# Moving the loads of the sorted groups' stored data from SP to ACT, and reading the row numbers of four sorted groups at once

## The chip, the cores and the metric

The kernel runs on one core of one Trainium2 chip. The metric is device time in microseconds (us) of a whole execution, lower is better; three executions of the kernel before gave a median of 6792.2 us. A few words used below: PE is the matrix engine (PEld its weight loads), DVE the vector engine, ACT the scalar engine, POOL the GpSimd engine and SP the sync engine. SP computes nothing: it issues DMAs (transfers between the chip's large memory and the on-chip buffers) and waits. "SPq" and "ACTq" mark what an engine's queue issues. Each engine works through its own list of instructions in order and waits on semaphores for the others.

## The reference

```python
x: (6250, 128); src, dst: 200000 edges, sorted by dst; edge_attr: (200000, 16)
for l in range(3):                                   # graph layers
    h = relu(concat([x[src], edge_attr]) @ W1[l] + b1[l]) @ W2[l] + b2[l]
    aggr = segment_sum(h, dst) / max(count, 1)
    x = x @ Wself[l] + bself[l] + aggr
x = layernorm(x0 + x)
# attention over the same edges
q, k, v = x @ Wq + bq, x @ Wk + bk, x @ Wv + bv
e = (k[src] * q[dst]).sum(-1) * tau
h = segment_softmax(e, dst) applied to v[src], summed by dst
out = layernorm(x + h)
```

## The kernel before, in words

The edges are cut into 392 groups of 512. In each of the three layers a message pass (`message_pass(layer)`) goes over all groups, and a short node update follows it; the attention over the same edges is the last large stage. 224 of the groups are "sorted" ones (S): their edges have been sorted by source once, so the node rows that they need lie close together, and are read as four windows of 128 consecutive rows of `x_parts` each. 168 are "natural" ones (N): POOL gathers their node rows by index, four indirect DMAs per group (`gather`, L1162).

One domain is 28 groups (units) in the order of `PATTERN`, "NSNSNSS" four times over, so 16 S and 12 N; a pass is 14 domains. `all_steps` writes the order of every engine out by hand: a few units before the loop, a loop over 13 domains whose body is 28 steps, and the last domain written out with constants. Each engine takes a unit at its own distance from step u:

- PE at step u makes the terms of unit u+2 (`s_terms`, L1294 and L1296: stored data times weights, plus one-hot rows times windows; or `n_terms`, L1281), then adds the messages of unit u-2 into the sums (`scatter`, L1324 for S, L1311 for N).
- ACT at step u makes the first part of unit u+1 (`first_part`, L1213, which waits for the scatter of unit u-3), then the second part of unit u (`second_part`, L1218), then copies the gather index of unit u+10 (L1178), which lets POOL gather for that unit.
- DVE at step u adds gathered rows to the terms of unit u+1 if it is N (L1357), then takes `rest` of unit u (L1379), the third part of unit u-1 (L1370), and accumulates (L1391; L1399 once per domain). At the head of the loop body it reads 13 numbers into registers (`load_bases`).

In the first pass, SP stores what the sorted and natural groups have built from the edge attributes (`s_stream`, `n_stream`), since it is the same in every layer. In the second and third pass SP loads it back. At step u (`load_later`) SP does three things if the unit is of that kind: `load_windows` of S unit u+8 (reads four row numbers from the buffer `block_row` into registers, then issues four window DMAs of 96 KB, L1112); the stored data of S unit u+6 (one DMA of 328 KB, L1140); or the stored data of N unit u+6 (one of 128 KB, L1143). There are four slots for windows and for the sorted groups' stored data, three for the natural groups'. The load of an S unit's stored data into its slot waits for the scatter of the S unit four S units earlier, which is seven units earlier, as each seven units hold four S:

```python
hold(sp, sums_made, LEAD + U0 + v.earlier(4) + 1)
sp.dma_start(streamS[:, v.slot, :], s_stream[bass.ds(v.k, 1), :, :]...)
```

`hold` is a semaphore wait followed by one increment of a counter that nobody waits for.

Of the kernel before, what the change touches and what calls it, by code (L numbers as in the profile page):

```python
# [15 lines left out]
N_NODES, N_EDGES, D, DE, N_LAYERS = 6250, 200000, 128, 16, 3  # L16
TILES = 4
# [18 lines left out]
S_GROUPS = S_EDGES // GROUP  # L36
# [9 lines left out]
LEAD = 32  # L46
# [17 lines left out]
def gnn_attention(nc, x, src, dst, edge_attr, W1, b1, W2, b2, Wself, bself, Wq, bq, Wk, bk, Wv, bv, out):  # L64
    ctx = ExitStack()
    with ctx:
        def sb(name, shape, dt=fp32):
            return ctx.enter_context(nc.sbuf_tensor(name, shape, dt))
# [4 lines left out]
        def sem(name):  # L73
            return ctx.enter_context(nc.semaphore(name))
# [16 lines left out]
        s_stream = nc.dram_tensor("s_stream", (S_GROUPS, P, STREAM), bf16, kind="Internal").ap()  # L91
# [17 lines left out]
        block_row = sb("block_row", [1, S_GROUPS * TILES], i32)  # L109
# [42 lines left out]
        streamS = work[:, :].bitcast(bf16)[:, stream_at:stream_at + 4 * STREAM].rearrange("p (s w) -> p s w", s=4)  # L152
# [136 lines left out]
        def hold(engine, semaphore, value):  # L289

            engine.wait_ge(semaphore, value)
            engine.sem_inc(s_tick, 1)  # L292
# [496 lines left out]
        s_stream_moved = [sem(f"s_stream_moved{n}") for n in range(4)]  # L789
# [17 lines left out]
        sums_made = sem("sums_made")  # L807
# [253 lines left out]
        def all_steps(engine, step, ahead, behind, begin=None):  # L1061
            for u in range(-ahead, behind):
                step(0, u)
            with engine.Fori(0, DOMAINS - 1) as it:
                if begin is not None:
                    begin(it)
                for u in range(behind, UNITS + behind):
                    step(it, u)
            if begin is not None:
                begin(DOMAINS - 1)  # L1070
            for u in range(behind, UNITS + behind):
                step(DOMAINS - 1, u)
# [6 lines left out]
        def message_pass(layer):  # L1079
            first_layer = layer == 0  # L1080
            N0, S0, U0 = layer * N_GROUPS, layer * S_GROUPS, layer * TOTAL
# [10 lines left out]
            with nc.Block() as block:  # L1092
                @block.sync
                def _(sp):
                    def store_stream(v):
                        if v.is_s():
                            hold(sp, place_onehot_made, v.k + 1)
                            hold(sp, stack_copied, v.at + 1)
                            sp.dma_start(s_stream[bass.ds(v.k, 1), :, :].rearrange("a p w -> (a p) w"), streamS[:, v.slot, :]).then_inc(s_stream_moved[v.slot], 16)
                        elif v.is_n():  # L1100
                            hold(sp, stack_copied, v.at + 1)
                            sp.dma_start(n_stream[bass.ds(v.k, 1), :, :].rearrange("a p w -> (a p) w"),
                                         stkN[:, v.place % 3, :, :].rearrange("p j f -> p (j f)")).then_inc(n_stream_moved[v.place % 3], 16)

                    rows = [nc.sync.alloc_register(f"row{layer}_{j}") for j in range(TILES)]

                    def load_windows(v):
                        nc.sync.load(rows, block_row[0:1, bass.ds(v.k * TILES, TILES)])
                        firsts = [nc.sync.snap(r, min_val=0, max_val=N_NODES - 1) for r in rows]
                        hold(sp, s_terms_made, LEAD + S0 + v.k - 3)  # L1110
                        for j in range(TILES):
                            sp.dma_start(window[:, v.slot, j, :, :].rearrange("p k f -> p (k f)"), x_parts[bass.ds(firsts[j], P), :]).then_inc(s_windows_in[v.slot], 16)  # L1112

                    def load_first(v):
                        if v.is_s():
                            hold(sp, source_onehot_made, LEAD + v.k - 1)
                            lane, half = v.it * (S_PER // 2) + v.place // 2, v.place % 2
                            sp.dma_start(srel[:, v.bank, :], srel_rows[bass.ds(lane, 1), half * GROUP:(half + 1) * GROUP].to_broadcast([P, GROUP])).then_inc(s_sources_in[v.bank], 16)
                            load_windows(v)
                        elif v.is_n():  # L1120
                            hold(sp, stack_rows_made, LEAD + v.earlier(N_SLOTS) + 1)
                            edges = GROUP
                            start = (v.k + S_GROUPS) * GROUP
                            if isinstance(v.k, int) and v.k >= N_GROUPS - 2:
                                edges = (REST, GROUP)[v.k - (N_GROUPS - 2)]
                                start = (start, N_EDGES - GROUP)[v.k - (N_GROUPS - 2)]
                            sp.dma_start(attr[0:edges // TILES, v.slot, :], edge_attr[bass.ds(start, edges), :].rearrange("(p j) k -> p (j k)", j=TILES)).then_inc(n_attributes_in[v.slot], 16)

                    def step_first(it, u):
                        load_first(Unit(it, u + 5))  # L1130
                        store_stream(Unit(it, u))

                    def load_later(it, u):
                        v = Unit(it, u + 8)
                        if v.is_s():
                            load_windows(v)
                        v = Unit(it, u + 6)
                        if v.is_s():
                            hold(sp, sums_made, LEAD + U0 + v.earlier(4) + 1)
                            sp.dma_start(streamS[:, v.slot, :], s_stream[bass.ds(v.k, 1), :, :].rearrange("a p w -> (a p) w")).then_inc(s_stream_moved[v.slot], 16)  # L1140
                        elif v.is_n():
                            hold(sp, n_terms_made, LEAD + N0 + v.k - 2)
                            sp.dma_start(stkN[:, v.place % 3, :, :].rearrange("p j f -> p (j f)"),  # L1143
                                         n_stream[bass.ds(v.k, 1), :, :].rearrange("a p w -> (a p) w")).then_inc(n_stream_moved[v.place % 3], 16)

                    if first_layer:
                        all_steps(sp, step_first, 5, 1)
                        for s in range(4):
                            sp.wait_ge(s_stream_moved[s], (S_GROUPS // 4 + 1) * 16)
                        for s in range(3):  # L1150
                            sp.wait_ge(n_stream_moved[s], (N_GROUPS // 3 + 1) * 16)
                    else:
                        all_steps(sp, load_later, 8, 1)

                @block.gpsimd
                def _(pool):
# [18 lines left out]
                def _(act):  # L1175
# [4 lines left out]
                    def copy_s_index(v):  # L1180
                        hold(act, stack_rows_made, LEAD + v.earlier(4) + 1)
                        nc.scalar.activation(idxS[v.slot][:, :], eidxT[:, bass.ds(v.k, 1), :].rearrange("p a j -> p (a j)"), ACT.Copy).then_inc(s_index_copied, 1)

                    def copy_index(it, u):
                        v = Unit(it, u + 10)
                        if v.is_n():
                            copy_n_index(v)
                        v = Unit(it, u + 6)
                        if v.is_s() and first_layer:
                            copy_s_index(v)  # L1190

                    def stack_part(v, k):
                        rows = srow[:, v.u % 2, :, 3 * k * DE:3 * (k + 1) * DE].rearrange("p j (m f) -> p j m f", m=3)
# [38 lines left out]
                    def step(it, u):  # L1232
                        v = Unit(it, u + 2)
                        if v.on and first_layer:
                            stack_copy(v)
                        v = Unit(it, u + 1)
                        if v.on:
                            first_part(v)
                        ahead = Unit(it, u + 3)
                        if ahead.on and first_layer:  # L1240
                            stack_part(ahead, 0)
                        v = Unit(it, u)
                        if v.on:
                            second_part(v)
                        if ahead.on and first_layer:
                            stack_part(ahead, 1)
                        copy_index(it, u)

                    for u in range(0, 6):
                        if Unit(0, u).is_s() and first_layer:  # L1250
                            copy_s_index(Unit(0, u))
# [3 lines left out]
                    for u in range(-3, 0):  # L1255
                        v = Unit(0, u + 2)
# [867 lines left out]
```

## Time and profile before

| | us |
|---|---|
| median of three runs | 6792.2 (6791.8 to 6795.73) |
| the profiled execution | 6793.06, its span 6791.4 |
| first message pass | about 300 to 2400 |
| second message pass, first gather to last sum | 2537.4 to 3505.8 |
| third message pass, first gather to last sum | 3608.8 to 4578.3 |
| attention over the edges | about 4700 to 6720 |
| busy over the span: PE, DVE, ACT, POOL | 4740.1 (70%), 4105.5 (60%), 2745.0 (40%), 4647.4 (68%) |

A shares-of-the-span view mixes stages with different limits, so the stages are to be read one by one. Issuing instructions of SP, ACT and POOL's queues are not counted as busy: an engine that only issues shows up in the timeline alone. The chain that ended last holds only the last stage (1% of the span), and says nothing on the message passes.

### The profile page before, as it was taken

The page shows a single profiled execution, that of the slowest core. Times are in us where ns is not written, and L with a number is a line of the kernel's source. Part 1 is how long each engine was busy: PE and PEld are TensorE (multiplying, and loading weights), DVE is VectorE, ACT ScalarE, POOL GpSimd, SP SyncE. Part 2 cuts the span into 40 slices and gives each one's busy share as a digit, 9 for nine tenths or more (in the row PEclk, how much of TensorE's full clock was granted, in tenths as well). Part 3 has the DMA queues.
Part 4 walks back from the last instruction along what each step waited for, and adds up shares of the span by engine and source line. Part 5 has one row for each costly group of instructions (what it writes and reads, how often), then busy time and mean ns, then how long its engine had stood idle before and what let it go on. Part 6 is the DMA issues. An engine that isn't in the chain of part 4 may idle for free. (4 is left out here: it accounts for less than half of the span.)

```text
span 6791.4 us, 178129 instructions
## 1 busy us (share of the span) xinstructions
PE 4740.1 (70%) x50910; PEld 3853.4 (57%) x50911; DVE 4105.5 (60%) x11937; ACT 2745.0 (40%) x7334; POOL 4647.4 (68%) x4681
## 2 busy tenths in 40 slices
PE   2056666566666647777775777775999998999996
PEld 2044444444444425555554555553778777777775
DVE  4655655555565566666664666666555555555556
ACT  2044444444444424444443444442333333333333
POOL 3177777777777747777756777762777777777773
PEclk6577777777777769999987999997555555555555
DMA  5145545455554428888866888873444444444444
GB/s 177 34 130 132 137 130 136 131 132 132 137 136 132 131 79 240 242 237 244 236 175 199 242 238 241 238 224 101 130 130 130 130 130 130 130 130 130 130 130 109
DMA packets 856092, 1066.83 MB, mean 157 GB/s; under 512 B 168056, under 2 KB 681639, under 8 KB 854648
## 3 DMA queue, kind: packets, MB, share of 16 engines
q1 hardware_dynamic: 677820, 637.62, 31.2%
q0 software_dynamic: 174032, 421.85, 24.4%
q8 instruction: 173, 2.83, 0.2%
q14 instruction: 375, 3.07, 0.1%
q10 hardware_dynamic: 3692, 1.45, 0.1%
HBM read 911.62 MB, written 145.98 MB: 156 GB/s over the span
## 5 line engine op out<-in xcount | busy, mean ns | idle before, releaser
L1162 POOL DMA_INDIRECT work<-gather_rows,idx x2016 | 2074.6, 1029 | 746.2 <-issue 576.8
L1724 POOL DMA_INDIRECT work<-kv_rows,idx x1568 | 1497.7, 955 | 515.1 <-issue 452.6
L1167 POOL DMA_INDIRECT extg<-ext_rows,idxS x896 | 889.8, 993 | 290.2 <-issue 271.1
L1798 PE MATMUL psB<-nodeT,shared 128*128 x3136 | 707.9, 388 | 38.3 <-ACT shared L1739 28.4
L1798 PEld LDWEIGHTS psB<-nodeT,shared 128*128 128x128 f32 x3136 | 659.7, 311 | 129.8 <-issue 127.9
L1324 PE MATMUL psG<-work,shared 128*128 128x272 fp8e4 x4032 | 637.7, 318 | 0.0
L1324 PE MATMUL psG<-work,maxB 128*128 128x272 fp8e4 x4032 | 627.1, 315 | 1.2 <-DVE maxB L1370 1.2
L1294 PE MATMUL psC<-wst,work 128*128 128x128 bf16 x1344 | 320.3, 238 | 390.6 <-DMA work<-s_stream 177.6
L1294 PE MATMUL psD<-wst,work 128*128 128x128 bf16 x1344 | 308.0, 229 | 379.1 <-DMA work<-s_stream 167.8
L1324 PEld LDWEIGHTS psG<-work,shared 128*128 128x128 bf16 x4032 | 439.4, 111 | 125.9
L1324 PEld LDWEIGHTS psG<-work,maxB 128*128 128x128 bf16 x4032 | 434.8, 110 | 125.2 <-issue 1.4
L1230 ACT ACTIVATE work<-psH 128x512 bf16<-128x512 bf16 x392 | 234.0, 597 | 599.3 <-PE psH L1271 568.5
L1218 ACT ACTIVATE shared<-work 128x512 bf16<-128x512 f32 x588 | 366.0, 622 | 236.8 <-DVE work L1379 235.4
L1218 ACT ACTIVATE maxB<-work 128x512 bf16<-128x512 f32 x588 | 366.3, 623 | 230.0 <-DVE work L1379 228.1
L1735 ACT ACTIVATE shared<-psA 128x256 f32<-128x256 f32 x392 | 150.1, 383 | 674.2 <-PE psA L1791 674.2
L1370 DVE TENSOR_TENSOR maxB<-work,maxB 128x512 bf16<-128x512 f32 x588 | 401.6, 683 | 0.3
L1370 DVE TENSOR_TENSOR shared<-work,shared 128x512 bf16<-128x512 f32 x588 | 401.4, 683 | 0.0
L1271 PE MATMUL psH<-ident_h,srow 128*128 128x128 bf16 x1568 | 189.3, 257 | 303.4 <-DVE srow L1419 303.1
L1296 PE MATMUL psC<-maxB,work 128*128 128x128 bf16 x4032 | 399.8, 241 | 0.0
L1294 PEld LDWEIGHTS psC<-wst,work 128*128 128x128 bf16 x1344 | 143.0, 106 | 450.8 <-issue 450.4
L1294 PEld LDWEIGHTS psD<-wst,work 128*128 128x128 bf16 x1344 | 137.0, 102 | 456.9 <-issue 456.0
L1409 DVE TENSOR_SCALAR work<-iotaD,extg 128x272 fp8e4<-128x272 f16 x896 | 288.5, 383 | 170.1 <-DMA extg<-ext_rows,idxS 169.5
(307 smaller groups left out, 11101.4 us busy)
## 6 DMA issues: line engine op xcount, KB each, us to landing
maxB<-x_parts SPq DMA_DIRECT2D x2688, 96.0 KB
work<-s_stream SPq DMA_DIRECT2D x448, 328.0 KB
s_stream<-work SPq DMA_DIRECT2D x224, 328.0 KB
work<-n_stream SPq DMA_DIRECT2D x336, 128.0 KB
work<-gather_rows,idx POOLq DMA_INDIRECT x2016
work<-srel_rows SPq DMA_DIRECT2D x224, 128.0 KB
work<-kv_rows,idx POOLq DMA_INDIRECT x1568
n_stream<-work SPq DMA_DIRECT2D x168, 128.0 KB
```

Of the source, the lines that this page charges most:

```text
L1162: nc.gpsimd.indirect_dma_start(msg[:, v.slot, j, :], None, gather_rows[0:N_NODES, :], bass.IndirectOffsetOnAxis(ap=idx[v.slot][:, j:j + 1] ...
L1167: nc.gpsimd.indirect_dma_start(extg[:, v.slot, j, :], None, ext_rows[:, :], bass.IndirectOffsetOnAxis(ap=idxS[v.slot][:, j:j + 1], axis=0) ...
L1218: nc.scalar.activation(parts_of(v)[:, 1, :, :], rest, ACT.Copy).then_inc(message_part1, 1)
L1230: nc.scalar.activation(out_rows, psH[:, 0:GROUP // 2].bitcast(bf16).rearrange("p (j f) -> p j f", j=TILES), ACT.Copy).then_inc(stack_copie ...
L1271: last = nc.tensor.transpose(psH[:, 0:GROUP // 2].bitcast(bf16)[:, j * P:(j + 1) * P], srow[:, v.u % 2, j, :], ident_h[:, :])
L1294: nc.tensor.matmul(total, stkS[:, v.slot, j, :], wst[:, layer, :], start=True, stop=False)
L1296: last = nc.tensor.matmul(total, ohs[:, v.slot, j, :], window[:, v.slot, j, k, :], start=False, stop=(k == 2))
L1324: last = nc.tensor.matmul(psG[:, 0:DWIN], whole[:, k, j, :], ohd[:, v.slot, j, :], start=(begins and k + j == 0), stop=(ends and k == 2 an ...
L1370: nc.vector.tensor_tensor(part(v, 2), rest_of(v), part(v, 1), ALU.subtract).then_inc(message_parts, 1)
L1409: last = nc.vector.tensor_scalar(ohd[:, v.slot, j, :], iotaD[:, :], extg[:, v.slot, j, DE:EXT], None, ALU.is_equal, saturate=False)
L1724: nc.gpsimd.indirect_dma_start(kv[:, u, j, :], None, kv_rows[0:N_NODES, :], bass.IndirectOffsetOnAxis(ap=idx[u][:, j:j + 1], axis=0)).then ...
L1798: last = nc.tensor.matmul(psB[:, j * WIN:(j + 1) * WIN], keysT[:, j * P:(j + 1) * P], nodeT[:, bass.ds(base, WIN)], start=True, stop=True)
```

## The change

ACT instead of SP issues the loads of the sorted groups' stored data in the second and third pass, for unit u+5 at the end of its step u (before: SP, unit u+6), behind the same wait for the scatter seven units earlier. The first five units' loads stand at the head of ACT's list. SP reads the row numbers of four sorted groups (16 numbers) with one load into 16 registers at every fourth sorted group, in all three passes, instead of 4 numbers for each group. At the head of each loop body the numbers read before are forgotten, which comes out even, as a domain has 16 sorted groups.

```diff
-                    rows = [nc.sync.alloc_register(f"row{layer}_{j}") for j in range(TILES)]
+                    rows = [nc.sync.alloc_register(f"row{layer}_{j}") for j in range(4 * TILES)]
+                    first_rows = []
+
+                    def forget_rows(it):
+                        first_rows.clear()
 
                     def load_windows(v):
-                        nc.sync.load(rows, block_row[0:1, bass.ds(v.k * TILES, TILES)])
-                        firsts = [nc.sync.snap(r, min_val=0, max_val=N_NODES - 1) for r in rows]
+                        if not first_rows:
+                            groups = min(4, S_GROUPS - v.k) if isinstance(v.k, int) else 4
+                            nc.sync.load(rows[0:groups * TILES], block_row[0:1, bass.ds(v.k * TILES, groups * TILES)])
+                            first_rows[:] = [nc.sync.snap(r, min_val=0, max_val=N_NODES - 1) for r in rows[0:groups * TILES]]
+                        firsts = [first_rows.pop(0) for _ in range(TILES)]
                         hold(sp, s_terms_made, LEAD + S0 + v.k - 3)
...
                         v = Unit(it, u + 6)
-                        if v.is_s():
-                            hold(sp, sums_made, LEAD + U0 + v.earlier(4) + 1)
-                            sp.dma_start(streamS[:, v.slot, :], s_stream[bass.ds(v.k, 1), :, :].rearrange("a p w -> (a p) w")).then_inc(s_stream_moved[v.slot], 16)
-                        elif v.is_n():
+                        if v.is_n():
...
-                        all_steps(sp, load_later, 8, 1)
+                        all_steps(sp, load_later, 8, 1, forget_rows)
...
+                    def load_s_data(v):
+                        if v.is_s() and not first_layer:
+                            hold(act, sums_made, LEAD + U0 + v.earlier(4) + 1)
+                            act.dma_start(streamS[:, v.slot, :], s_stream[bass.ds(v.k, 1), :, :].rearrange("a p w -> (a p) w")).then_inc(s_stream_moved[v.slot], 16)
...
                         copy_index(it, u)
-
+                        load_s_data(Unit(it, u + 5))
+
+                    for u in range(0, 5):
+                        load_s_data(Unit(0, u))
```

## Rows read from the trace of the kernel before

**Rows 1.** Busy time of one stretch of the second pass (PE, PEld, DVE, ACT, POOL, then TensorE clock, DMA share, GB/s)

```profile
2600.00:3400.00 800.00, 564.92 (x7438) 465.45 (x7435) 551.74 (x1083) 381.09 (x790) 579.73 (x565) 0.97 0.82 239
```

**Rows 2.** Groups of POOL's instructions, in 400 to 2300 us, then in 2600 to 3400

```profile
L1167 POOL DMA_INDIRECT extg<-ext_rows,idxS x821 | 814.1, 992 | 267.3 <-issue 248.5 <-ACT idxS L1182 18.8
L1162 POOL DMA_INDIRECT work<-gather_rows,idx x616 | 631.9, 1026 | 187.8 <-issue 183.8 <-ACT idxS L1182 4.0
...
L1162 POOL DMA_INDIRECT work<-gather_rows,idx x565 | 581.2, 1029 | 220.6 <-issue 157.5 <-ACT idx L1178 63.0
```

**Rows 3.** Waits of SP's queue between 2560 and 3420 us (total, times, longest)

```profile
SPq L292 <- PE psG L1324: 9.6, 11, 1.7
```

**Rows 4.** Timeline of SP: four neighbours in the loop body, then its head (start, us)

```profile
2902.98 1.89 SPq L1112 DMA_DIRECT2D maxB<-x_parts  x4
2905.23 0.33 SPq L1140 DMA_DIRECT2D work<-s_stream  x1
2905.92 0.33 SPq L1143 DMA_DIRECT2D work<-n_stream  x1
2907.10 1.89 SPq L1112 DMA_DIRECT2D maxB<-x_parts  x4
...
3033.28 0.33 SPq L1140 DMA_DIRECT2D work<-s_stream  x1
3037.53 0.34 SPq L1143 DMA_DIRECT2D work<-n_stream  x1
```

**Rows 5.** Waits of PE between 2560 and 3420 us, the two longest in total

```profile
PE psD L1294 <- DMA work<-s_stream: 81.2, 74, 2.5
PE psC L1294 <- DMA work<-s_stream: 75.9, 50, 3.5
```

**Rows 6.** DVE's sum once per domain: second pass, its last, the third pass's last (ns; first and last start)

```profile
L1399 DVE TENSOR_TENSOR acc<-acc,psG x13: 436/439/440, 2620.3 to 3444.0; 128x272 f32 x13
...
L1399 DVE TENSOR_TENSOR acc<-acc,psG x1: 439/439/439, 3505.4 to 3505.4; 128x272 f32 x1
...
L1399 DVE TENSOR_TENSOR acc<-acc,psG x1: 439/439/439, 4577.9 to 4577.9; 128x272 f32 x1
```

**Rows 7.** POOL's gathers of the second pass with their idle time, then of the third

```profile
L1162 POOL DMA_INDIRECT work<-gather_rows,idx x672: 946/952/1471, 2537.4 to 3482.9; - x168
...
  ACT idx L1178: 73.3, 69
...
L1162 POOL DMA_INDIRECT work<-gather_rows,idx x672: 946/952/1471, 3608.8 to 4556.7; - x168
```

**Rows 8.** Timeline: issue of stored data and the terms that wait for it, twice

```profile
2703.99 0.33 SPq L1140 DMA_DIRECT2D work<-s_stream  x1
...
2707.88 0.22 PE L1294 MATMUL psD<-wst,work 128*128 128x128 bf16 x1 [0.96 <-DMA work<-s_stream]
...
3292.35 0.33 SPq L1140 DMA_DIRECT2D work<-s_stream  x1
...
3296.92 0.22 PE L1294 MATMUL psD<-wst,work 128*128 128x128 bf16 x1 [0.75 <-DMA work<-s_stream]
```

**Rows 9.** Timeline of PE: the scatter of an S unit, and of an N unit

```profile
2910.47 1.55 PE L1324 MATMUL psG<-work,shared 128*128 128x272 fp8e4 x12
...
3059.98 0.46 PE L1311 MATMUL psE<-onehot,shared 128*128 128x32 bf16 x12
```

**Rows 10.** Timeline of DVE at the head of a loop body

```profile
2966.64 0.69 DVE L1357 TENSOR_TENSOR work<-psA,work 128x512 f32<-128x512 f32 x1 [2.13 <-issue]
```

**Rows 11.** Timeline of ACT's queue at the kernel's start

```profile
0.86 0.43 ACTq L483 DMA_DIRECT2D acc<-in_src  x1
```

**Rows 12.** Timeline: a gather and the addition that waits for it; the pass's last addition

```profile
2541.30 0.95 POOL L1162 DMA_INDIRECT work<-gather_rows,idx  x1 [0.31 <-issue]
...
2545.01 0.69 DVE L1357 TENSOR_TENSOR work<-psA,work 128x512 f32<-128x512 f32 x1 [28.78 <-DMA work<-gather_rows,idx]
...
3495.87 0.69 DVE L1357 TENSOR_TENSOR work<-psB,work 128x512 f32<-128x512 f32 x1 [1.75 <-PE psB L1281]
```

More of the change, by code:

```diff
@@ L1146, in _ @@
                     if first_layer:
-                        all_steps(sp, step_first, 5, 1)
+                        all_steps(sp, step_first, 5, 1, forget_rows)
                         for s in range(4):
```

## The prediction

> **What bounds the kernel now.** The change touches only the message passes, so I read the profile by stage. First the busy times by windows. In the second pass no engine is full: PE 565, DVE 552, ACT 381, POOL 580 of 800 us, and the DMA engines 82% [rows 1]. So either a chain through several engines or an engine whose work is not counted as busy sets the pace.
>
> Next, POOL's groups. In the first pass POOL's 1437 gathers take 1446 us and stand 455 us idle before them, of which only 23 are a wait for ACT: 1901 of 1900 us are filled [rows 2]. The first pass is bound by POOL's gathers (112 per domain), and nothing in the change touches those. In the second pass POOL has only 48 gathers per domain, and stands waiting for ACT's index copies as well [rows 2], so there something else is slower.
>
> Then PE's waits: the largest are for the stored data, 157 us of a stretch of 860 [rows 5]. Who makes it late? SP's own waits in that stretch are 9.6 us in total [rows 3], so SP is nearly never held up, and its timeline shows it issuing without pause [rows 4]. The reader is to see the price of each piece there: four windows 1.89 us; a gap of 0.36 before a load of stored data; that load 0.33; a gap of 0.36 and 0.33 for the natural groups' load; and a gap of 0.85 before the next windows, in which the row numbers are read. At the head of the loop body SP stands 3.92 us (3033.61 to 3037.53).
>
> For a domain: 16 x (1.89 + 0.85) = 43.8; 28 loads x 0.69 = 19.3; the head 3.92 - 0.36 = 3.6; together 66.7 us. The domains follow each other at (3444.0 - 2620.3) / 12 = 68.6 us [rows 6]. SP is 97% full: **SP's issuing bounds the second and third pass**. One more row bears on this: the last domain, where SP works with constants, takes 3505.4 - 3444.0 = 61.4 us [rows 6].
>
> **The change part by part.**
>
> *Moved off SP.* 16 loads of stored data per domain at 0.33 + 0.36 = 0.69 us [rows 4] are 11.0 us. *Row numbers.* The gap before windows is 0.85 against 0.36 for a plain wait, so reading four numbers costs 0.49 us. Twelve of sixteen reads go: 5.9 us, if a read of 16 costs what one of 4 does. No row has a read of 16 on SP. Below: 0.49. Above: DVE's head of the body, which reads 13 numbers, stands 2.13 us in all [rows 10]; scaled to 16 that is 2.6 us. I take 1.5, between the two. SP's domain becomes 16 x (1.89 + 0.36) + 12 x 0.69 + 3.6 + 4 x 1.5 = 53.9 us (50 to 58 by the two ends). Even the upper end is far under what comes next, so SP goes off the path, and its head stop too: windows are asked for six to seven units ahead and natural data about five, some 11 us, against 3.9.
>
> *Added to ACT.* 16 issues per domain. In the loop I bound one by SP's 0.33 + 0.36 = 0.69 from below and, with the 0.43 of ACT's issues at the start [rows 11], 0.8 from above: 11 to 13 us. ACT is busy 381 of 800 us, 33 of 68.6 per domain, so 46 of 64: room enough. The added wait is for scatter u-2, and the next instruction behind it, `first_part` of unit u+2, waits for that very scatter already. What is delayed is that first part, the DVE work behind it, and the index copy of the next step, by 0.7 to 0.8 us; nothing is held for a new reason. The first part's path to the next scatter (0.8 for the issue, then ACT 0.6, DVE 0.7 and 0.7, for N another 1.0, some 3.8) runs beside the transfer below (4.4), so it is hidden by it; without that cover it would cost 16 x 0.8 = 13 us a domain.
>
> *First pass.* Only SP's reads change, and POOL is full: 0. At the head of each later pass ACT issues two loads (units 1 and 3) before its first index copies: 2 x 0.45, so 0.9 us later, per pass.
>
> **What is late next.** Two candidates.
>
> (a) *POOL.* 1.029 us for a gather and 157.5 / 506 = 0.31 for the unavoidable pause (506 is the number of such pauses in the same stretch): 1.34 us [rows 2], 48 of them 64.3 us per domain.
>
> (b) *The slot loop.* The load for unit x+7 may go only after scatter x, and scatter x+3 stands behind terms x+7 on PE. In seven units (S at 1, 3, 5, 6) the longest path holds two such hops. A hop: 0.1 for the wait, 0.36, the transfer, four terms x 0.22 = 0.9 [rows 8], scatter 1.55 [rows 9]. From issue to terms the two pairs shown are 3.9 and 4.6; they are the first and last waited-for pair of a stretch of 600 us with 140 loads, whose mean is 4.4. Twice (0.46 + 4.4 + 0.9 + 1.55) plus 0.6 for the natural units' pieces between (0.46 [rows 9], rest estimated) is 15.2 us for seven, 60.9 for 28. That this is the 61.4 of the last domain, where SP was light, speaks for the loop. With ACT's dearer issue (+0.1, eight times) and DVE's stop at the body's head (2.1 [rows 10]) it is 63.8.
>
> So POOL at 64.3 is next, the slot loop close under it. Two processes this close rub: I add stops of 10 us a pass, where POOL waits on ACT's index copies (73.3 us in 69 pauses now, 52 more than 69 plain ones [rows 7]).
>
> **The sum.** Second pass: first to last gather 945.5 us now [rows 7]; then 671 x 1.34 + 10 = 909. From the last gather's start to the end of the last sum, 22.9 us now; with POOL last, 0.95 + 2.8 for the landing (2542.25 to 2545.01) + 9.9 from the last addition to the end [rows 12] = 13.7. Saved: 36.5 + 9.2 = 45.7. Third pass: 947.9 - 909 = 38.9 and 21.6 - 13.7 = 7.9: 46.8. Less 1.8 for the heads: 90.7 us. The profiled execution took 6793.1, so 6702; the median stands 0.9 lower: **6701 us**, 1.3% faster.
>
> **A rule of the Trainium skill against it.** Rows 4 show issuing at 0.69 us a load filling SP, so taking it away must help. The Trainium skill (DMA: Bandwidth & Descriptors, "Issuing engines are not separate DMA queues") says that DMAs issued from different engines run on the same 16 engines, and that a second issuer saves only issue time, usually small beside the transfer. By that rule the time would stay at about 6792; here the saved issue time is itself the bound, by the row. The same page ("Queues, rings and completion order") has each DMA engine take turns between the queues; by that the stored data, no longer behind 384 KB of windows in one queue, would land about 0.3 us sooner (an estimate), which leaves POOL the bound and the sum as it is.
>
> **The rivals.**
>
> 1. *The slot loop binds instead of POOL.* The DMA engines go from 82% [rows 1] to 82 x 68.6 / 64.3 = 87%, and transfers may take longer. A domain grows by 8 us for each us of transfer: at 4.8 us it is 67.0, which saves 1.6 x 13 x 2 = 42 us: about 6750. For it: 63.8 is only 0.5 under POOL. Against: the stored data leaves the windows' queue. Chance 0.17.
>
> 2. *Slower.* The same loop, at its own break-even: 63.8 + 8 x 0.6 = 68.6, so a transfer of 5.0 us. Beyond it the kernel loses; at 5.4 us a domain takes 71.8, and 3.2 x 26 = 83 us are added: 6875. What would do it is that SP, now ahead, keeps the DMA engines filled with windows in front of a load that cannot be asked for earlier, because of its slot. For it: the longest waits are 3.5 us already [rows 5]. Against: the last domain, where SP was light, ran at 61.4. Chance 0.07.
>
> 3. *No change.* SP was not the bound, or the issue time is given back elsewhere: the skill's rule, as a mechanism: ACT's 0.8 us per issue lands on the path after all. Over a domain that is 13 us, and 4.3 of them would use up the step from 68.6 to 64.3. It would need the first part's path to be the longest in a third of the cases; ACT's 419 idle us of 800 [rows 1] and the slot loop's longer path speak against it. 6792, chance 0.06.
>
> My forecast has 0.70.
>
> **How the numbers follow.** The remaining 0.70 is POOL-bound, from 6680 (no rubbing, 20 less) to 6720. Rivals 1 and 3 lie above. The range 6675 to 6765 holds the forecast and most of rival 1, and leaves out rivals 2 and 3 and the tails. A change under 0.2% (14 us) can't be told from none. Faster by over 0.2%: 0.70 + 0.16 = 0.86; within: rival 3 and the rest of rival 1, 0.07; slower: 0.07.
>
> **What would show it.** SP's timeline without the stored data's loads, with pauses, and waits of tens of us. POOL nearly without waits for ACT in the second and third pass; domains of 64.3 to 65.3 us; the last gather nearer to the pass's end, 14 us instead of 23. A first pass and an attention as long as now. ACT's queue with 448 loads. If PE's waits for stored data stay above 100 us and POOL keeps waiting for ACT, rival 1 or 2 holds; if SP still has no waits, the bound was misread.

## The result, and the profile after

Six executions of the changed kernel gave a median of 6690.7 us (6671.8 to 6703.7), six of the kernel before 6797.7 us. The ratio is 0.9843, 95% interval 0.9825 to 0.986: 1.6% faster, well clear of noise. The forecast was 6701 in a range of 6675 to 6765. The profiled execution has a span of 6690.6 us against 6791.4.

The busy times of the same stretch as in [rows 1] (PE, PEld, DVE, ACT, POOL, TensorE clock, DMA share, GB/s):

```profile
2600.00:3400.00 800.00, 583.61 (x7924) 495.92 (x7922) 572.80 (x1152) 412.63 (x842) 618.01 (x596) 0.97 0.86 254
```

POOL's gathers in that stretch, as in [rows 2]:

```profile
L1166 POOL DMA_INDIRECT work<-gather_rows,idx x596 | 618.0, 1037 | 181.8 <-issue 170.5 <-ACT idx L1182 11.3
```

618.0 + 181.8 is 799.8 of 800 us: POOL, which waited for ACT's index copies before [rows 2], is now filled to the last microsecond by gathers of 1.037 us and pauses of 0.30. The waits of SP's queue, of PE and of DVE in the same 800 us, each view cut to its longest:

```profile
SPq L292 <- PE psC L1308: 80.3, 64, 3.3
SPq L292 <- PE psD L1308: 41.4, 38, 3.2
```

```profile
PE psC L1306 <- DMA work<-s_stream: 89.8, 67, 2.5
PE psD L1306 <- DMA work<-s_stream: 55.4, 47, 2.0
```

```profile
DVE work L1369 <- DMA work<-gather_rows,idx: 174.5, 113, 3.5
```

SP, which waited 9.6 us of 860 [rows 3], now waits 122 of 800, for the terms that free the windows' slots: it is ahead. DVE waits 174.5 us for gathered rows. In the same view of the kernel before there is no such wait; its longest is

```profile
DVE acc L1391 <- PE psE L1311: 50.9, 34, 3.6
```

But PE's waits for the stored data, 145 of 800 us, are the same 18% of the time as before [rows 5]. That is the line to stop at: if POOL alone set the pace, the stored data need not be awaited. The sum once per domain, second pass and the last of the third:

```profile
L1411 DVE TENSOR_TENSOR acc<-acc,psG x12: 425/428/440, 2622.3 to 3333.3; 128x272 f32 x12
...
L1411 DVE TENSOR_TENSOR acc<-acc,psG x1: 439/439/439, 3397.8 to 3397.8; 128x272 f32 x1
...
L1411 DVE TENSOR_TENSOR acc<-acc,psG x1: 437/437/437, 3459.8 to 3459.8; 128x272 f32 x1
...
L1411 DVE TENSOR_TENSOR acc<-acc,psG x1: 436/436/436, 4475.7 to 4475.7; 128x272 f32 x1
```

A domain takes (3333.3 - 2622.3) / 11 = 64.6 us, where it took 68.6 [rows 6]; the last one 62.0 against 61.4. The gathers of the two passes, as in [rows 7]:

```profile
L1166 POOL DMA_INDIRECT work<-gather_rows,idx x672: 947/952/1481, 2541.9 to 3442.4; - x168
...
L1166 POOL DMA_INDIRECT work<-gather_rows,idx x672: 947/952/1484, 3564.5 to 4460.9; - x168
```

The second pass lasts 918.3 us instead of 968.4, the third 911.6 instead of 969.5: 108 us less. Seven come back elsewhere: the second pass starts 4.5 us later (3.6 more than the 0.9 of ACT's two loads, from the stages before it), the two stages behind the passes are 1.3 and 1.4 us longer. These are single us out of one trace of each kernel, and their cause was not looked for. How SP reads row numbers in the changed kernel, and how it did before:

```profile
L1114 SPq TENSOR_LOAD <-block_row x171: 313/975/1028, 318.4 to 4443.4; - x171
...
L1115 SPq FUSED_REGOPS  x339: 38/157/188, 319.4 to 4444.4; - x170
```

```profile
L1108 SPq TENSOR_LOAD <-block_row x672: 294/299/569, 318.0 to 4559.2; - x168
...
L1109 SPq FUSED_REGOPS  x672: 96/118/127, 318.3 to 4559.5; - x168
```

A read of 16 numbers costs 0.98 + 2 x 0.16 = 1.3 us, one of four 0.30 + 0.12 = 0.42. One read of 16 in place of four of four is 1.3 us against 1.7: a batch saves 0.4 us, where it would save 1.3 if a read of 16 cost what one of four does. And the stored data, from ACT's issue to PE's terms, first and last waited-for pair of the stretch of [rows 8]:

```profile
2700.54 0.34 ACTq L1199 DMA_DIRECT2D work<-s_stream  x1
...
2705.64 0.22 PE L1306 MATMUL psC<-wst,work 128*128 128x128 bf16 x1 [2.41 <-DMA work<-s_stream]
...
3293.68 0.34 ACTq L1199 DMA_DIRECT2D work<-s_stream  x1
...
3299.28 0.22 PE L1306 MATMUL psD<-wst,work 128*128 128x128 bf16 x1 [1.11 <-DMA work<-s_stream]
```

5.1 and 5.6 us; the mean of the 84 pairs between 2700 and 3300 us for which PE waited is 5.0, where it was 4.4. From issue to use it became longer, though ACT's queue holds nothing else in these passes.

### The profile page after: what moved, and what is told of

It reads as the page before. It is cut to its first block and busy times, and to the rows that moved or that the text cites. A ratio compares the mean times of both kernels' runs of the same rounds, so it can differ in the third digit from the quotient of the medians.

```text
span 6690.6 us, 176868 instructions
## 1 busy us (share of the span) xinstructions
PE 4685.5 (70%) x50910; PEld 3839.6 (57%) x50911; DVE 4078.1 (61%) x11937; ACT 2756.3 (41%) x7334; POOL 4654.1 (70%) x4681
## 5 line engine op out<-in xcount | busy, mean ns | idle before, releaser
L1736 POOL DMA_INDIRECT work<-kv_rows,idx x1568 | 1498.9, 956 | 515.0 <-issue 454.1
L1832 PEld LDWEIGHTS psE<-shared,work 128*128 128x128 bf16 x9408 | 345.3, 110 | 51.2 <-issue 48.8
```

The costliest lines, as they stand in the source:

```text
L1736: nc.gpsimd.indirect_dma_start(kv[:, u, j, :], None, kv_rows[0:N_NODES, :], bass.IndirectOffsetOnAxis(ap=idx[u][:, j:j + 1], axis=0)).then ...
L1832: nc.tensor.matmul(psE[:, 0:WIN], v[:, j, a * D:(a + 1) * D], p[:, b, j, :], start=(i + j == 0), stop=(i == len(pairs) - 1 and j == TILES ...
```

## The experiments

Ratios are to the kernel before, run on the same chip. "Domain" is the step of the sum once per domain in the second pass.

**1. Only the move.** SP reads four numbers per group as before:

```diff
-                        if not first_rows:
-                            groups = ...
-                            nc.sync.load(rows[0:groups * TILES], ...)
+                        nc.sync.load(rows, block_row[0:1, bass.ds(v.k * TILES, TILES)])
```

> Only the loads of the stored data go to ACT; SP reads four row numbers per sorted group as before. My theory (SP's issuing was the bound, POOL's gathers are the next): SP's domain is 66.7 - 11.0 = 55.7 us, under POOL's 64.3, so the whole gain is here already: domains of 64.3 to 65 us, a time equal to that of the changed kernel, 6675 to 6705. Rival (the reads matter as much as their share of SP's time, 2.7 of 13.7 us): a fifth of the gain is missing, 6710 or more.

Measured: 6690.1 us, ratio 0.9843 (0.9829 to 0.9858), as expected, with domains of (3332.6 - 2626.9) / 11 = 64.2:

```profile
L1404 DVE TENSOR_TENSOR acc<-acc,psG x12: 422/434/439, 2626.9 to 3332.6; 128x272 f32 x12
```

The whole gain is the move's; the reads add nothing to it. The stored data take 5.0 us from issue to terms here too, so it is not the batched reads that lengthened them.

**2. Only the reads.** The kernel before with `load_windows` and `forget_rows` of the changed one; SP issues all loads.

> Only the reads are changed: SP still issues all loads. In the trace of the changed kernel a read of 16 numbers takes 0.98 us and two register operations of 0.16 behind it, 1.3 us, against 0.30 + 0.12 for four numbers. So four reads save 16 x 0.42 - 4 x 1.3 = 1.5 us per domain, or 2.7 if the whole 0.49 us gap goes each time. My theory: SP still bounds, domains of 66 to 67 us, 40 to 70 us faster than the kernel before: 6725 to 6755. Rival (the reads are the larger part): at POOL's 64.3, 6690. Rival (a long read holds up windows): no change, 6792.

Measured: 6853.4 us, ratio 1.0087 (1.0072 to 1.0102): slower by 54 us. All three expectations missed. Domains, SP's waits in 2600 to 3400 us, and SP's timeline around a read:

```profile
L1406 DVE TENSOR_TENSOR acc<-acc,psG x11: 436/439/441, 2615.5 to 3322.2; 128x272 f32 x11
```

```profile
SPq L292 <- PE psG L1331: 59.4, 54, 2.6
```

```profile
2917.97 0.33 SPq L1147 DMA_DIRECT2D work<-s_stream  x1
2918.64 1.89 SPq L1119 DMA_DIRECT2D maxB<-x_parts  x4
2920.87 0.33 SPq L1147 DMA_DIRECT2D work<-s_stream  x1
2921.54 0.33 SPq L1150 DMA_DIRECT2D work<-n_stream  x1
2923.65 1.89 SPq L1119 DMA_DIRECT2D maxB<-x_parts  x4
```

A domain takes 706.7 / 10 = 70.7 us. SP stands 1.78 us (2921.87 to 2923.65) at a read and 0.33 before the other windows, where it stood 0.85 each time. Summed over a domain it has 2.5 us less to do, yet it now waits 5.3 us per domain (59.4 / 11.3) for the scatters that free the slots, against 0.8 before. A reading that fits, and that no run tests apart: between reads SP is quick and runs into the slots; at a read it stops, and the slots do not let it have worked ahead for that.

**3. Three gathers by POOL, the fourth tile by SP**, in the changed kernel; the fourth tile's values are other ones.

```diff
-                            for j in range(TILES):
+                            for j in range(TILES if first_layer else TILES - 1):
...
+                            hold(sp, message_parts, LEAD + U0 + v.earlier(N_SLOTS) + 1)
+                            sp.dma_start(msg[:, v.slot, TILES - 1, :], gather_rows[0:P, :]).then_inc(fourth_in[v.slot], 16)
```

> In the second and third pass POOL gathers three of the four tiles of a natural group; the fourth is read by SP with a plain DMA from the first 128 rows, so the bytes moved stay the same and the values of that tile are other ones. POOL's domain falls to 36 x 1.34 = 48 us, SP's rises to about 61. Theory A (POOL alone bounds the changed kernel): domains fall to the slot loop's 61 to 63 us, 40 to 90 us faster than the changed kernel, 6600 to 6650. Theory B (the slot loop, whose transfer takes 5.0 us from issue to terms in the changed kernel, bounds it as much as POOL): domains stay at 64 to 65 us, 6675 to 6700.

Measured: 6731.0 us, ratio 0.991 (0.9892 to 0.9928), domains of 65.7: outside both expected ranges, and slower than the changed kernel with a quarter of POOL's work in these passes gone. So POOL alone does not bound it. The edit also loads SP; the cleaner test is number 5.

**4. The same edit in the kernel before.**

> The same edit in the kernel before: POOL loses a quarter of its gathers in the second and third pass, SP gets 12 more loads of 0.69 us per domain. My theory (SP's issuing bounds the kernel before): domains rise by 8.3 us, 28 domains give 230 us, so about 7020. Rival (SP was not the bound, a chain or POOL was): no change or faster, 6700 to 6800.

Measured: 6953.6 us, ratio 1.023 (1.0214 to 1.0246), domains of (3445.3 - 2628.5) / 11 = 74.3, 5.7 more where 8.3 were expected. The domains and SP's waits in 2600 to 3400 us:

```profile
L1404 DVE TENSOR_TENSOR acc<-acc,psG x12: 436/439/441, 2628.5 to 3445.3; 128x272 f32 x12
```

```profile
SPq L292 <- PE psG L1327: 4.8, 16, 0.5
```

The 12 loads that are added come out at 0.48 us each, not 0.69; in the third experiment's timeline such a load follows 0.20 us behind the one before it instead of 0.36 (its address is fixed; whether that is why was not tried). SP still waits for nearly nothing, 4.8 of 800 us, so its longer list is paid in full. Taking work from POOL and giving it to SP costs 154 us: SP bounds the kernel before.

**5, 6, 7. Less for POOL, a shorter transfer, and both**, in the changed kernel. Number 5 leaves the fourth gather out; number 6 loads half of the stored data for 15 of 16 groups; number 7 does both.

```diff
-                            for j in range(TILES):
+                            for j in range(TILES if first_layer else TILES - 1):
...
+                            width = STREAM if v.place == 3 or (isinstance(v.k, int) and v.k < 4) else STREAM // 2
-                            act.dma_start(streamS[:, v.slot, :], s_stream[bass.ds(v.k, 1), :, :]...
+                            act.dma_start(streamS[:, v.slot, 0:width], s_stream[bass.ds(v.k, 1), :, 0:width]...
```

> The changed kernel, but in the second and third pass POOL gathers three of four tiles of a natural group and nobody reads the fourth (its old values stay): 12 of 48 gathers and 0.8 of some 16 MB per domain are left out, SP and ACT issue what they did. POOL's domain is 48 us. Theory A (POOL bounds the changed kernel, and the slot loop is well below): domains of 60 to 62 us, 6590 to 6640. Theory B (the slot loop, with its longer transfer of 5.0 us, stands right beside POOL): domains of 63.5 to 64.5 us, 6660 to 6690.

> The changed kernel, but in the second and third pass only half of each sorted group's stored data is loaded (except the first of each slot and one of 16): 164 instead of 328 KB, the rest of the slot keeps old values; 2.5 of 16 MB per domain are left out. The transfer on the slot loop gets shorter by some 0.7 us or more, POOL has its 48 gathers. POOL theory: domains stay at 64.2 us (48 x 1.34), 6675 to 6690. Slot-loop theory: domains fall by 8 us per us of transfer, to 59 us, 6550 to 6600.

> Both of the former together. If POOL and the slot loop bound the changed kernel side by side, only both together help much: domains of 57 to 60 us, 6520 to 6590. If one alone was the bound, this is as fast as its own test.

Measured, with the domain sums of 5, 6 and 7 below ("issue to terms" is the mean of the pairs between 2700 and 3300 us for which PE waited):

| | us | ratio | domain | issue to terms |
|---|---|---|---|---|
| changed kernel | 6690.7 | 0.984 | 64.6 | 5.0 |
| 5, fewer gathers | 6645.0 | 0.977 (0.975 to 0.979) | 63.3 | 4.8 |
| 6, half the stored data | 6681.3 | 0.982 (0.981 to 0.984) | 64.7 | 4.0 |
| 7, both | 6482.9 | 0.953 (0.951 to 0.954) | 58.1 | 4.1 |

```profile
L1411 DVE TENSOR_TENSOR acc<-acc,psG x13: 431/437/440, 2616.5 to 3375.6; 128x272 f32 x13
```

```profile
L1412 DVE TENSOR_TENSOR acc<-acc,psG x13: 425/433/435, 2609.5 to 3385.7; 128x272 f32 x13
```

```profile
L1412 DVE TENSOR_TENSOR acc<-acc,psG x14: 426/433/439, 2615.4 to 3370.6; 128x272 f32 x14
```

One gives 46 us, the other 9, both 208. That is the mark of two bounds side by side: POOL's 64.3 and the slot loop. Number 5 fell between its two expectations, number 6 came out as the POOL theory has it, and number 7 was 37 us faster than the range given for it.

**8. Half the stored data in the kernel before.**

> The kernel before with half of the stored data loaded, as in the changed kernel's test; SP issues as many DMAs as before. My theory (SP's issuing bounds the kernel before, 66.7 of 68.6 us): domains fall to 66.7 to 67.5 us at most, 6740 to 6792. Rival (the slot loop with SP's stops in it bounds the kernel before): a shorter transfer lets PE catch up after the stop, domains of 62 to 65 us, 6600 to 6700.

Measured: 6755.2 us, ratio 0.9925 (0.9908 to 0.9941), domains of (3365.4 - 2629.3) / 11 = 66.9. The domains, and SP's waits in 2600 to 3400 us:

```profile
L1400 DVE TENSOR_TENSOR acc<-acc,psG x12: 436/439/441, 2629.3 to 3365.4; 128x272 f32 x12
```

```profile
SPq L292 <- PE psG L1325: 2.5, 6, 0.7
```

The stored data now take 3.3 us from issue to terms instead of 4.4. By the slot loop's sum that would be worth 8 x 1.1 = 9 us a domain; it gives 1.7, down to SP's own sum of 66.7 and no lower. The loop is not what held the kernel before; its share is at most the 1.9 us a domain that stood above SP's sum, of which 1.7 go here.

**9. The reads with a short one at the head.** As number 2, but the first read behind the head of SP's loop body is of one group.

```diff
+                            if head[0]:
+                                groups = 1
+                                head[0] = False
```

> Only the reads are changed, as in the second experiment (6853 us, domains of 70.6 and 71.6), but the first read behind the head of SP's loop body is of one group, the others of four: 1, 4, 4, 4, 3. Theory (in the second experiment the read of 16 numbers stands right behind SP's stop of some 4 us at the head and lengthens one and the same hold-up, which the slots do not let it make good): domains fall by 1 to 2 us to 69 to 70, 6800 to 6830. Rival (any long read stalls as much, wherever it stands): no change, or slower by the fifth read, 6853 to 6870.

Measured: 6848.2 us, ratio 1.007 (1.0058 to 1.0083). Domains of 71.5 in the second pass (70.7 in number 2) and of (4421.7 - 3728.5) / 10 = 69.3 in the third (71.7). The theory that the place of the read matters does not stand: number 9 is 5 us faster, within the spread of either.

**10. Two halves.** The changed kernel, ACT loading each group's stored data with two DMAs.

```diff
+                            for n in range(2):
+                                act.dma_start(streamS[:, v.slot, n * STREAM // 2:(n + 1) * STREAM // 2], ...
```

> The changed kernel, but ACT loads the stored data of a sorted group with two DMAs of 164 KB instead of one of 328: the same bytes, 16 more issues on ACT per domain at 0.35 to 0.55 us. My theory (ACT's issue stands beside the transfer, POOL is the bound): the issue of the second half comes 0.4 us later, and the slot loop grows by that at most; POOL's 64.3 hides most of it, domains of 64.5 to 66.5, 6690 to 6735. Rival (each issue of ACT lies on the path): 16 x 0.5 = 8 us a domain, 28 of them 220 us, 6900.

Measured: 6734.0 us, ratio 0.9903 (0.989 to 0.9916), domains of 64.5 in the second and 66.9 in the third pass. 448 more issues on ACT cost 43 us, 0.1 us each on average, not 0.5. The two passes differ. In the loop of the second they cost nothing, and POOL waits for ACT's index copies 11.6 us of 700; in the third they cost some 2.5 us a domain, and POOL waits 40.9 us of 700. So the issue mostly stands beside something else, but not always; why the third pass differs was not tried.

**11. The slot loop opened.** The stored data goes in two parts by who reads it. The terms' part (192 KB) needs only the terms of four groups before, which ACT has waited for already; the scatter's part waits as before, but is not needed until PE scatters that group.

```diff
+                    def load_s_terms_data(v):
+                        if v.is_s() and not first_layer:
+                            hold(act, s_terms_made, LEAD + S0 + v.k - 3)
+                            act.dma_start(streamS[:, v.slot, 0:TERMS], ...).then_inc(s_stream_moved[v.slot], 16)
...
+                        load_s_terms_data(Unit(it, u + 8))
                         load_s_data(Unit(it, u + 5))        # now TERMS:STREAM, s_places_in[v.slot]
...
+                                hold(pe, s_places_in[v.slot], times(v, 4, layer - 1, 16) + 16)
```

> The changed kernel, with the stored data of a sorted group loaded in two parts by what reads them: the part that PE's terms read (192 KB of 328) waits only for the terms of the group four before and is asked for eight units ahead; the part that the scatter reads (136 KB) waits for that scatter as before, five units ahead. The scatter needs it seven units later and not five, so the slot loop is opened. Nothing is left out; ACT issues twice as many loads. If POOL's gathers are the other bound, domains stay at POOL's 64.2 us and the time at 6670 to 6690. If ACT's issues lie on a path (rival), it is slower, as two halves were: 6735.

> The split load, and POOL gathering three of four tiles as in the fifth experiment (6645 us, domains of 63 us; a quarter of the gathered rows is left out). Theory: what bounded the fifth was the slot loop; with it opened and POOL at 48 us, domains fall to 56 to 60 us, 6480 to 6570. Rival (a chain without the stored data's slots, or ACT with two issues per group, bounds there): domains stay at 62 to 64 us, 6640 or more.

Measured: the split load alone 6688.2 us, ratio 0.9847 (0.9829 to 0.9866), domains of (3333.4 - 2626.7) / 11 = 64.2, the same as the changed kernel. Its domains, busy times, POOL's waits, and the longest of PE's waits (in 2600 to 3400 us):

```profile
L1423 DVE TENSOR_TENSOR acc<-acc,psG x12: 422/430/432, 2626.7 to 3333.4; 128x272 f32 x12
```

```profile
2600.00:3300.00 700.00, 545.35 (x6991) 457.54 (x6989) 501.74 (x1015) 363.08 (x743) 540.52 (x524) 0.93 0.86 257
```

```profile
POOL work L1168 <- issue: 151.2, 496, 0.3
POOL work L1168 <- ACT idx L1184: 8.5, 28, 0.3
```

```profile
PE psD L1316 <- DVE work L1403: 38.7, 26, 3.0
```

PE's view has no wait for stored data left, where the changed kernel has 145 us of them, and the time is the same: POOL, again full (540.5 + 159.7 of 700 us), sets it, and the changed kernel's waits for stored data cost nothing.

**12. With fewer gathers** 6386.0 us, ratio 0.9406 (0.939 to 0.9424), faster than the range that was expected. The domain sums of 12 (716.9 / 13 = 55.1 in the second pass, 616.1 / 12 = 51.3 in the third), and busy times and POOL's waits of 700 us of it:

```profile
L1423 DVE TENSOR_TENSOR acc<-acc,psG x14: 427/430/437, 2616.8 to 3333.7; 128x272 f32 x14
...
L1423 DVE TENSOR_TENSOR acc<-acc,psG x13: 426/430/432, 3507.9 to 4124.0; 128x272 f32 x13
```

```profile
2600.00:3300.00 700.00, 595.21 (x8067) 512.28 (x8065) 574.13 (x1169) 403.29 (x855) 487.01 (x455) 0.95 0.92 282
```

```profile
POOL work L1168 <- issue: 125.1, 402, 0.6
POOL work L1168 <- ACT idx L1184: 88.1, 53, 4.1
```

Against number 5 only the split differs: 63.3 us become 55.1. It was the slot loop that held number 5, and ACT's 32 issues per domain hold nothing at 55. SP waits only 6.7 of these 700 us, so it is close to full again. The DMA engines reach 92% and 282 GB/s, so their 86% and 254 GB/s were no limit in the changed kernel. No version that computes everything beat the changed kernel: POOL's gathers are the floor of all of them.

## Why the prediction was right

**What bounds the kernel before.** SP's issuing, as forecast. Three tests agree: SP relieved of 11.0 us gives all of the gain (number 1); SP loaded with 12 more issues costs 154 us, though POOL has a quarter less to do (number 4); a shorter transfer stops at 66.9, SP's sum of 66.7 (number 8).

**The move.** Its 11.0 us took SP off the path, and its head stop with it: SP now waits 122 us of 800.

**The reads.** A read of 16 was taken at 1.5 us above the plain gap, four to a domain, which comes near (1.78 - 0.36 = 1.4), and rightly off the path. What was not seen is the sign of the edit alone: without the move it costs 54 us. A sum that fits is the loop's 60.9, the head's 3.9 and four stops of 1.78 - 0.33, together 70.6 against 70.7 measured. It was made after the result, and is no proof: made the same way for the kernel before, with sixteen stops of 0.85 - 0.33, it gives 73.1 against 68.6. That stops add to the loop, because slots keep SP from working ahead, is argued from this sum and from SP's waits; number 9 did not test it apart, since by it the place of a read makes no difference. Why the batch costs 54 us by itself stays open.

**ACT.** An issue costs 0.34 and a pause of 0.2 before the next ACTIVATE, under the 0.7 to 0.8 that was taken. That it is hidden was right: 16 more of them a domain cost 0.1 us each (number 10), and the 16 more of number 11 cost nothing. That it is the transfer that hides it was not shown apart from POOL being full.

**What is late next.** POOL at 64.3: measured 64.6. The gathers of a pass were put at 909 us, with 10 for stops; they took 900.5 and 896.4, and the 671 at 1.34 are 899, so there are no stops at all: two bounds this close did not rub. The tail was put at 13.7 and is 17.8 and 15.2: in the second pass the last gather took 6.3 us from its end to the addition (3443.38 to 3449.72), where 2.8 was read at the start of a pass. Saved: 108.0 in the passes, where 92.5 was forecast before the heads; 7.2 lost outside, where 1.8 was. So part of the closeness is luck: the gathers were put 21 us too long, the tails 6 us too short and the loss outside 5 us too small, which cancels half of it and leaves the forecast 10 us high.

**The slot loop** was sized at 63.8 from a transfer of 4.4 us and DVE's stop of 2.1. The transfer was 5.0, which by that sum would give 68.6, rival 2's break-even; the domain took 64.6. So a term of the working is too large. Without DVE's stop of 2.1 and ACT's dearer issue it gives 4 x (2 x (0.46 + 5.0 + 0.9 + 1.55) + 0.6) = 65.7 for the changed kernel, 64.1 for number 5 (63.3 measured), and 58.5 for number 7's transfer of 4.1 (58.1 measured). It runs up to 1 us high, but orders them rightly; that these two terms do not lie in the loop is argued from this, not shown. The last domain's 61.4, taken as a sign for the loop, is a weak one: with the loop opened (number 11) the last domain still takes 3457.9 - 3397.6 = 60.3. Rival 1 was thus half true: the loop does stand at the bound, though at no cost here, as number 11 shows.

**Two rules of the Trainium skill.** That a second issuer saves only issue time (DMA: Bandwidth & Descriptors, "Issuing engines are not separate DMA queues") is borne out: the moved loads landed no sooner. Their issue time is also small beside the transfer, 0.69 us against 4.4, as the Trainium skill says there; but SP's queue was full of it, and so it was everything here. The estimate from the turns between queues (the same page of the Trainium skill, "Queues, rings and completion order"), 0.3 us sooner, for which the prediction shows no working, had the wrong sign: 0.6 later, in a kernel that moves 254 GB/s instead of 239 and lets SP send eight windows in a row. The higher rate alone does not explain it: with half the bytes the stored data take 4.0 us issued by ACT at 216 GB/s (number 6), and 3.3 us issued by SP at 205 GB/s (number 8). Whether it is the windows in a row, the queue of its own or the issuing engine stays open.

## What to carry to other kernels

An engine that only issues DMAs has no busy time in a profile: add up its issues, pauses and reads over one turn of the loop, and compare with the turn. If they agree and it never waits, it is the likely bound, and moving issues to an engine that waits anyway may be nearly free, as it was here; a run that adds issues to the suspect settles it. Where a buffer's slot is freed late in the loop, write down the round trip (freed, issued, landed, used, freed), and split the load by reader if a part of it is freed earlier. When removing each of two suspects gives little, remove both before calling either innocent: here 46 and 9 us became 208.

## What had not been expected

- Batching SP's reads of row numbers, fewer instructions for the same work, made the kernel 54 us slower by itself. SP then stops once for 1.78 us in place of four times 0.85; that it cannot work ahead for that behind four slots is argued, not shown.
- A read of 16 numbers takes 0.98 us against 0.30 for four: by these two, little of it is a fixed cost.
- The load of 328 KB took longer in a queue of its own (5.0 us from issue to use) than behind the windows in a shared one (4.4).
- POOL's gathers in the message passes take 1.03 to 1.04 us, those of the attention 0.96 with the same waits between (1498.9 us for 1568 in the page of the changed kernel). The median is 0.952 and 0.954, so it is a part of the gathers, up to 1.5 us long, that makes the difference. Where the 0.07 to 0.08 us come from was not tried; they are worth some 4 us of a domain, now that POOL is the floor.
